# Reordering the steps of layer 0 in a two-layer attention and mixture-of-experts kernel on eight cores

## The chip, the cores and the metric

One Trainium2 chip, all 8 cores, one launch. The time is the device time in microseconds of the slowest core. The cores don't talk to each other.

## The reference, cut to what matters

x is (4, 512, 128). Two layers, each x = x + attention(norm(x)) * silu(experts(norm(x))):

```python
# layer 0 attention: 16 heads of 8, one global token in front, blocks of 64, block-causal
attn = softmax(where(blk_q >= blk_k, q @ k.T * scale, -inf)); out = (attn @ v) @ proj_w.T + proj_b
# layer 0 experts: 8 experts, top 2 by softmax of the router
gate = minimum(gu[..., :I], 7); up = clip(gu[..., I:], -7, 7)
act = (up + 1) * gate * sigmoid(1.702 * gate)
down = einsum('tei,eih->teh', act, down_proj) + down_bias   # then weighted by the router
# layer 1: 16 heads of 64 over 128 wide x with relative bias; 15 experts, top 3, and a shared one
```

## The kernel before, in words

Two cores share one batch item. In layer 0 each computes all 512 rows of it (its first key and query place is the global token), in layer 1 its own half of the queries. Matrix products whose inputs are float32 are done in three fp16 passes where accuracy needs it (`three_passes`, L111: high by high, low by high, high by low), or in float32.

Each engine has its own hand-written instruction list in `layer0` (L749): TensorE, VectorE (`dve`), ScalarE (`act`), GpSimd (`pool`) and the DMA queue of SyncE. Every list is in order; engines meet by semaphores alone. The attention's 16 heads go in four quads of 4 heads (`NG0` = 4), and a quad takes 6 steps (`ROUNDS`), so 24 steps (`STEPS`) in all. The loop variable t runs from 6 to 29, `place(t)` gives the quad and i, the step in it. A step holds work of four kinds:

- **Maxima**, one quad ahead. `tensor_maxima` (L438) makes plain score products of two heads into banks 0 and 1, once VectorE has taken the maxima of the step before (`max_taken`). `vector_maxima` (L462) reduces them; after each third step `vector_lone` (L481) folds in the lone key. When a quad's six are done, `tensor_rows` (L489) copies the query rows less their maxima through bank 2 and `scalar_rows` (L500) keeps them as fp16.
- **Scores, exponentials and PV**. `tensor_transposed` (L504) makes transposed scores of two heads in banks 2 and 3 once the exponential of the step before is done (`exp_done`), `scalar_exp` (L521) writes them to a ring of three buffers `a_pt`, and `tensor_weighted` (L530) multiplies by the values (PV) once every two steps into bank 4, three times a quad. At its end `scalar_kept` (L549) copies bank 4, `tensor_turned` (L555) transposes it and `vector_normalise` (L561) divides by the sums.
- **Units** of the experts. Expert e has two units of 128 hidden columns, 16 units in all, four a quad. `tensor_part` (L616) makes gate and up (six products of 512 columns) in banks 5 and 6; VectorE adds the bias and limits the gate (`vector_gate`, L630), ScalarE makes `up` and the tanh (L638, L647), VectorE clamps up (L654) and makes the glu (L659) in the step after the unit; GpSimd multiplies the two (`gpsimd_hidden`, L664). All gate, tanh and up buffers are rings of 3, hidden is a ring of 4.
- **Down** of an expert once both its units are hidden (`tensor_down`, L680: 16 float32 products of 128 columns in bank 7), and `vector_accumulate` (L701: four weighted additions) in the step after.

Before, in a quad, units stand at steps 0, 1, 3 and 4, down products at 1 (odd expert of the quad before) and 4, PV at 1, 3 and 5, the row copy for the next quad at the end of step 5. Each TensorE step begins with maxima(t) and scores(t - 6), then the turn, the unit, down, rows and PV. After the steps come the last turn, down 7, the transposes of z (`tensor_turn`, L786), ScalarE's copy `zts`, the projection (`tensor_out`, L793), and on VectorE the bias sum (L929) and the gated update of x (`update`, L721).

Beside these go the router's transposes and its bias product (L260, L270; quad 0 alone), the splits of gate and up weights of a later expert (L603, L607) and of layer 1's attention weights (`later`, at the steps with a unit; L1684, L1694), whose DMA ring on SyncE waits for the splits.

Of the kernel before, what the change touches and what calls it, by code (L numbers as in the profile page):

```python
# [30 lines left out]
NG0 = H // G  # L31
# [547 lines left out]
def experts0(nc, m, xh, xl, w, gu_split, cw, acc, bank, route, maxima_taken,  # L579
             scores_done):  # L580
# [12 lines left out]
    outs = [bank[:, 7, :]] * (E0 - 1) + [bank[:, 3, :]]  # L593
# [86 lines left out]
    def tensor_down(pe, e, down_loaded):  # L680
# [5 lines left out]
        if e == 0:  # L686
            down_loaded(pe)
            pe.wait_ge(route["acc_ready"], 1)
        elif e < E0 - 1:
            pe.wait_ge(s["accumulated"], e)  # L690
        else:
            scores_done(pe)
# [56 lines left out]
def layer0(nc, m, k, x, w, loaded, later, const_parts):  # L749
# [3 lines left out]
    with ExitStack() as ctx:  # L753
# [21 lines left out]
                       lambda pe: pe.wait_ge(att["max_taken"], STEPS),  # L775
                       lambda pe: pe.wait_ge(att["exp_done"], STEPS))
# [27 lines left out]
        def unit_at(t):  # L804

            quad, i = place(t)
            return 4 * quad + (0, 1, None, 2, 3, None)[i] if i % 3 < 2 and quad >= 0 else None
# [4 lines left out]
        def down_at(t):  # L812

            quad, i = place(t)
            if i == 4 and quad >= 0:
                return 2 * quad
            return 2 * quad - 1 if i == 1 and quad >= 1 else None

        def late_at(t):

            return unit_at(t)

# [7 lines left out]
        def _(pe):  # L830
# [20 lines left out]
            pe.wait_ge(g["preset"], 4)  # L851
            for t in steps:
                quad, i = place(t)
                if t < STEPS:
                    att["tensor_maxima"](pe, t)
                att["tensor_transposed"](pe, t - ROUNDS)
                if i == 0 and quad >= 1:
# [8 lines left out]
                if t == ROUNDS + 2:  # L866
                    loaded["rows"](pe)
                    route["tensor_bias"](pe)
                if down_at(t) is not None:
                    moe["tensor_down"](pe, down_at(t), loaded["down"])  # L870
                if i == ROUNDS - 1 and quad + 1 < NG0:
                    att["tensor_rows"](pe, quad + 1)
                if i % 2 == 1:
                    att["tensor_weighted"](pe, 3 * quad + i // 2)
            att["tensor_turned"](pe, NG0 - 1)
            moe["tensor_down"](pe, E0 - 1, loaded["down"])
# [5 lines left out]
        def _(dve):  # L882
# [23 lines left out]
            for t in steps:  # L906
# [11 lines left out]
                if i == 0 and quad >= 1:  # L918
                    att["vector_normalise"](dve, quad - 1)
                if t == ROUNDS + 2:  # L920
                    route["vector_acc"](dve)
                if down_at(t - 1) is not None:
                    moe["vector_accumulate"](dve, down_at(t - 1))
            moe["vector_hidden"](dve, UNITS0 - 1)
            att["vector_normalise"](dve, NG0 - 1)
            moe["vector_accumulate"](dve, E0 - 1)
            upd["vector_gate"](dve)
            dve.wait_ge(g["out_ready"], 1)
# [5 lines left out]
        def _(act):  # L934
# [20 lines left out]
            for t in steps:  # L955
                quad, i = place(t)
                att["scalar_exp"](act, t - ROUNDS)
# [855 lines left out]
```

## Time and profile before

| | us |
|---|---|
| median of 3 runs (228.22 to 248.36) | 229.75 |
| the profiled execution | 230.69 |
| its span, slowest core (4) | 228.9 |
| spans of the 8 cores | 221.5 to 228.9 |
| TensorE, VectorE busy of the span | 194.4, 173.4 |
| ScalarE, GpSimd busy of the span | 132.1, 95.6 |

The profile is of the slowest core. A quad's borders are easiest to find by the row copy (TensorE, L494), the step's by the maxima (L449). Lengths of products contain their drain, so the time from start to start tells what a group costs. PEclk is the clock that TensorE was granted, as a share of 2.4 GHz.

### The profile page before, as it was taken

Reading aid. Unit: us, or ns where it says so; the run is one execution under the profiler, and the core shown is the slowest. Engines: PE = TensorE matmul, PEld = TensorE weight load, DVE = VectorE, ACT = ScalarE, POOL = GpSimd, SP = SyncE. Lnnn points to the kernel's source line nnn. Section 1 sums busy time; section 2 is a strip of 40 time slices with the busy share of each in tenths; the row PEclk is TensorE's granted clock in tenths of the full one; section 3 lists DMA queues with packets and bytes.
Section 4 is the critical chain, followed back from the end, with each engine's and each line's share of the span. In section 5 each row is a group of like instructions: output and inputs, shape, how many; then the busy total and the mean of one; then the engine's idle time right before and its main releaser. Section 6 shows DMA issues by size and latency. Waiting matters only on the chain. (4 is left out here: it accounts for less than half of the span.)

```text
span 228.9 us, 4531 instructions; the slowest of 8 cores (221.5 to 228.9 us)
## 1 busy us (share of the span) xinstructions
PE 194.4 (85%) x1663; PEld 115.2 (50%) x1663; DVE 173.4 (76%) x411; ACT 132.1 (58%) x241; POOL 95.6 (42%) x114
## 2 busy tenths in 40 slices
PE   7399985979796797869878787939999999999991
PEld 2125111334452554545266433526777877887891
DVE  0825797658878878956786659997799999999464
ACT  4033333466765776666652045935778887887930
POOL 7650210153726454562540360430466456546720
PEclk9855555578999999988999999985999999999999
DMA  6958971001120301000000460000000000000000
GB/s 117 314 170 213 232 153 48 19 27 51 45 69 23 74 22 46 25 24 17 10 0 0 109 261 0 1 3 0 0 4 3 0 3 0 3 0 4 4 0 23
DMA packets 11589, 12.11 MB, mean 53 GB/s; under 512 B 616, under 2 KB 9624, under 8 KB 11440
## 3 DMA queue, kind: packets, MB, share of 16 engines
q1 hardware_dynamic: 11424, 11.55, 19.2%
q10 hardware_dynamic: 144, 0.28, 0.4%
q8 instruction: 13, 0.21, 0.4%
q14 instruction: 8, 0.07, 0.1%
HBM read 11.66 MB, written 0.17 MB: 52 GB/s over the span
## 5 line engine op out<-in xcount | busy, mean ns | idle before, releaser
L1139 POOL TENSOR_TENSOR a_pl<-a_p,a_ph 128x1024 f16<-128x1024 f32 (+1 forms) x16 | 33.1, 2069 | 33.4 <-ACT a_ph L1132 33.4
L669 POOL TENSOR_TENSOR e_hid<-e_th,e_up 128x512 f32<-128x512 f32 x15 | 19.6, 1304 | 20.2 <-issue 13.7
L1124 ACT ACTIVATE a_p<-bank 128x512 f32<-128x512 f32 x32 | 19.1, 598 | 14.7 <-PE bank L1112 13.9
L527 ACT ACTIVATE a_pt<-bank 128x1024 f32<-128x1024 f32 (+2 forms) x24 | 21.1, 880 | 10.2 <-PE bank L514 10.2
L1696 POOL TENSOR_TENSOR late_l<-w_late,late_h 128x256 f16<-128x256 f32 x16 | 11.4, 713 | 25.9 <-ACT late_h L1687 25.8
L1081 DVE TENSOR_REDUCE a_mx<-bank 128x1 f16<-128x512 f32 x32 | 20.5, 685 | 0.1
L474 DVE TENSOR_REDUCE a_top<-bank 128x2 f16<-128x384 f32 (+2 forms) x24 | 19.0, 823 | 1.6 <-PE bank L449 1.6
L644 ACT ACTIVATE e_up<-bank,e_upb 128x512 f32<-128x512 f32 x16 | 11.0, 687 | 12.1 <-PE bank L116 12.1
L1111 PE MATMUL bank<-a_q,a_k 128*128 128x256 f16 x64 | 17.1, 282 | 0.0
L1112 PE MATMUL bank<-a_q,a_k 128*128 128x256 f16 x64 | 17.1, 282 | 0.0
L1132 ACT ACTIVATE a_ph<-a_p 128x1024 f16<-128x1024 f32 x16 | 16.9, 1054 | 0.4
L609 POOL TENSOR_TENSOR w_gul<-w_gu,w_guh 128x512 f16<-128x512 f32 x8 | 9.2, 1156 | 17.9 <-ACT w_guh L605 17.9
L635 DVE TENSOR_SCALAR e_gate<-bank,more 128x512 f32<-128x512 f32 x16 | 11.9, 744 | 5.8 <-PE bank L116 5.7
L696 PEld LDWEIGHTS bank<-w_down,e_hid 128*128 128x128 f32 x128 | 15.5, 192 | 1.0
L696 PE MATMUL bank<-w_down,e_hid 128*128 128x128 f32 x128 | 15.6, 275 | 0.0
L113 PE MATMUL bank<-xh,w_guh 128*128 128x512 f16 x32 | 14.2, 443 | 0.8 <-DVE e_gate L635 0.8
L1071 PE MATMUL bank<-a_k,a_q 128*128 128x512 f16 x32 | 10.9, 395 | 4.4 <-DVE a_k L1062 4.4
L114 PE MATMUL bank<-xh,w_gul 128*128 128x512 f16 x32 | 14.2, 443 | 0.0
L449 PE MATMUL bank<-k,q 32*128 32x192 f16 (+3 forms) x64 | 11.0, 386 | 3.7 <-DVE a_tile L470 2.5
L116 PE MATMUL bank<-xl,w_guh 128*128 128x512 f16 x32 | 14.1, 442 | 0.0
L123 PE MATMUL bank<-idle 128*128 128x512 f16 x40 | 12.2, 459 | 2.2 <-POOL idle L977 1.3
L1162 PE MATMUL bank<-v_parts,a_pl 128*128 128x65 f16 x128 | 13.4, 193 | 0.1
(207 smaller groups left out, 551.5 us busy)
## 6 DMA issues: line engine op xcount, KB each, us to landing
han<-rb_scratch SPq DMA_DIRECT2D x3, 1024.0 KB, 10.9
w_gu<-in_gu SPq DMA_DIRECT2D x8, 256.0 KB, 5.3
w_late<-in_late SPq DMA_DIRECT2D x16, 128.0 KB, 2.1
w_e<-in_e SPq DMA_DIRECT2D x4, 512.0 KB, 8.2
w_down<-in_down SPq DMA_DIRECT2D x1, 1024.0 KB, 10.8
more<-in_more SPq DMA_DIRECT2D x1, 553.0 KB, 7.2
first<-in_first ACTq DMA_DIRECT2D x1, 269.5 KB, 3.7
x<-in_x SPq DMA_DIRECT2D x1, 256.0 KB, 4.9
```

What stands on the lines that cost most here:

```text
L113: nc.tensor.matmul(out, wh, xh, start=not begun, stop=False)
L114: nc.tensor.matmul(out, wl, xh, start=False, stop=False)
L474: ins = nc.vector.reduce_max(top[:, g % 2, i, 64 * pair:64 * pair + 64:32], smax[:, :, at:at + SEEN[i]], AXX)
L527: nc.scalar.activation(pt[:, c % 3, 2 * pair:2 * pair + 2, 0:w], st[:, :, 0:w], ACT.Exp, scale=scale).then_inc(s["exp_done"], 1)
L669: nc.gpsimd.tensor_tensor(hid[:, u % 4, :], th[:, u % 3, :], up[:, u % 3, :], ALU.mult).then_inc(s["hid_done"], 1)
L696: ins = nc.tensor.matmul(out[:, i * C:(i + 1) * C], hid[:, (2 * e + half) % 4, i * P:(i + 1) * P], w["down"][:, e, half, :], start=half == ...
L1081: nc.vector.reduce_max(mx[:, h % 2, i:i + 1], smax[:, i, :], AXX).then_inc(s["max_taken"], 1)
L1111: nc.tensor.matmul(ob, k2[:, h % 3, keys], q2[:, h % 3, :], start=True, stop=False)
L1112: ins = nc.tensor.matmul(ob, k1[:, h % 3, keys], q1[:, h % 3, :], start=False, stop=old < 0)
L1124: nc.scalar.activation(p32[:, h % 2, 2 * u:2 * u + 2, :], st[:, u, :].rearrange("p (c n) -> p c n", c=2), ACT.Exp).then_inc(s["exp_done"], 1)
L1132: nc.scalar.activation(ph[:, h % 2], p32[:, h % 2], ACT.Copy).then_inc(s["hi_ready"], 1)
L1139: nc.gpsimd.tensor_tensor(pl[:, h % 2, some], p32[:, h % 2, some], ph[:, h % 2, some], ALU.subtract).then_inc(s["lo_ready"], 1)
```

## The change

Units go to steps 0, 2, 3, 5 in quads 0 to 2, and to 0, 1, 2, 3 in quad 3; down products stay at 1 and 4, but in quad 3 stand at 1, 3 and 5, all in bank 7; PV stands at the next even step, ahead of down; maxima and scores of step t + 1 are issued at the end of step t; the row copy stands first in step 5; the turn and the normalisation go from step 0 to 1, and ScalarE's copy of the PV sums from step 5 to step 0 of the next quad, behind the tanh. On ScalarE the row copy comes right behind the exponential of step 5. At the end VectorE makes the update's gate ahead of the last normalisation, and ScalarE the update's tanh ahead of `zts`.

```diff
--- before.py
+++ after.py
@@ -576,8 +576,7 @@
             "z_ready": s["z_ready"], "exp_done": s["exp_done"], "max_taken": s["max_taken"]}
 
 
-def experts0(nc, m, xh, xl, w, gu_split, cw, acc, bank, route, maxima_taken,
-             scores_done):
+def experts0(nc, m, xh, xl, w, gu_split, cw, acc, bank, route, maxima_taken):
 
     first_spare = UNITS0 - 3
 
@@ -590,7 +589,7 @@
 
         return u - 2 if u > first_spare else u - 1
 
-    outs = [bank[:, 7, :]] * (E0 - 1) + [bank[:, 3, :]]
+    outs = [bank[:, 7, :]] * E0
     upb = m.sb("e0_upb", [P, E0, 2])
     gate = m.sb("e0_gate", [P, 3, S])
     th = m.sb("e0_th", [P, 3, S])
@@ -686,10 +685,8 @@
         if e == 0:
             down_loaded(pe)
             pe.wait_ge(route["acc_ready"], 1)
-        elif e < E0 - 1:
+        else:
             pe.wait_ge(s["accumulated"], e)
-        else:
-            scores_done(pe)
         out = outs[e]
         for i in range(NT):
             for half in range(2):
@@ -772,8 +769,7 @@
                         lambda pe: pe.wait_ge(norm["hi_ready"], 1))
         att = attention0(nc, m, k, q4, k4, v0, z0, bank, proj, g["preset"])
         moe = experts0(nc, m, xh, xl, w, loaded["gu_split"], cw, acc, bank, route,
-                       lambda pe: pe.wait_ge(att["max_taken"], STEPS),
-                       lambda pe: pe.wait_ge(att["exp_done"], STEPS))
+                       lambda pe: pe.wait_ge(att["max_taken"], STEPS))
         upd = update(nc, m, "u0", NT, x[:], s[:], acc, lambda eng: eng.wait_ge(g["s_ready"], 1),
                      lambda eng: eng.wait_ge(moe["accumulated"], E0))
         zt, proj_out = bank[:, 0, :], bank[:, 1, :].rearrange("p (t c) -> p t c", c=C)
@@ -804,7 +800,10 @@
         def unit_at(t):
 
             quad, i = place(t)
-            return 4 * quad + (0, 1, None, 2, 3, None)[i] if i % 3 < 2 and quad >= 0 else None
+            if quad < 0:
+                return None
+            slot = ((0, None, 1, 2, None, 3) if quad < NG0 - 1 else (0, 1, 2, 3, None, None))[i]
+            return None if slot is None else 4 * quad + slot
 
         def glu_at(t):
             return unit_at(t - 1) if t > ROUNDS else None
@@ -812,13 +811,20 @@
         def down_at(t):
 
             quad, i = place(t)
-            if i == 4 and quad >= 0:
-                return 2 * quad
-            return 2 * quad - 1 if i == 1 and quad >= 1 else None
+            if i == 1:
+                return 2 * quad - 1 if quad >= 1 else None
+            if quad == NG0 - 1:
+                return {3: E0 - 2, 5: E0 - 1}.get(i)
+            return 2 * quad if i == 4 and quad >= 0 else None
 
         def late_at(t):
 
             return unit_at(t)
+
+        def weighted_at(t):
+
+            quad, i = place(t)
+            return 3 * quad + i // 2 - 1 if i % 2 == 0 and t > ROUNDS else None
 
         def split_at(t):
 
@@ -849,12 +855,13 @@
             pe.wait_ge(route["lg_taken"], 1)
             att["tensor_rows"](pe, 0)
             pe.wait_ge(g["preset"], 4)
+            att["tensor_maxima"](pe, ROUNDS)
+            att["tensor_transposed"](pe, 0)
             for t in steps:
                 quad, i = place(t)
-                if t < STEPS:
-                    att["tensor_maxima"](pe, t)
-                att["tensor_transposed"](pe, t - ROUNDS)
-                if i == 0 and quad >= 1:
+                if i == ROUNDS - 1 and quad + 1 < NG0:
+                    att["tensor_rows"](pe, quad + 1)
+                if i == 1 and quad >= 1:
                     att["tensor_turned"](pe, quad - 1)
                 if unit_at(t) is not None:
                     for part in range(2):
@@ -866,14 +873,16 @@
                 if t == ROUNDS + 2:
                     loaded["rows"](pe)
                     route["tensor_bias"](pe)
+                if weighted_at(t) is not None:
+                    att["tensor_weighted"](pe, weighted_at(t))
                 if down_at(t) is not None:
                     moe["tensor_down"](pe, down_at(t), loaded["down"])
-                if i == ROUNDS - 1 and quad + 1 < NG0:
-                    att["tensor_rows"](pe, quad + 1)
-                if i % 2 == 1:
-                    att["tensor_weighted"](pe, 3 * quad + i // 2)
+                if t + 1 < STEPS:
+                    att["tensor_maxima"](pe, t + 1)
+                if t + 1 - ROUNDS < STEPS:
+                    att["tensor_transposed"](pe, t + 1 - ROUNDS)
+            att["tensor_weighted"](pe, 3 * NG0 - 1)
             att["tensor_turned"](pe, NG0 - 1)
-            moe["tensor_down"](pe, E0 - 1, loaded["down"])
             tensor_turn(pe)
             tensor_out(pe)
             keep_busy(nc, k["idle"], bank[:, 6, :], BUSY[2])
@@ -915,16 +924,17 @@
                     moe["vector_glu"](dve, glu_at(t))
                 if unit_at(t) is not None:
                     moe["vector_clamp"](dve, unit_at(t))
-                if i == 0 and quad >= 1:
+                if i == 1 and quad >= 1:
                     att["vector_normalise"](dve, quad - 1)
                 if t == ROUNDS + 2:
                     route["vector_acc"](dve)
+                if glu_at(t) == UNITS0 - 1:
+                    moe["vector_hidden"](dve, UNITS0 - 1)
                 if down_at(t - 1) is not None:
                     moe["vector_accumulate"](dve, down_at(t - 1))
-            moe["vector_hidden"](dve, UNITS0 - 1)
-            att["vector_normalise"](dve, NG0 - 1)
             moe["vector_accumulate"](dve, E0 - 1)
             upd["vector_gate"](dve)
+            att["vector_normalise"](dve, NG0 - 1)
             dve.wait_ge(g["out_ready"], 1)
             nc.vector.tensor_tensor(s[:], proj_out, w["proj0_b"].unsqueeze(1).to_broadcast(
                 [P, NT, C]), ALU.add).then_inc(g["s_ready"], 1)
@@ -955,22 +965,23 @@
             for t in steps:
                 quad, i = place(t)
                 att["scalar_exp"](act, t - ROUNDS)
+                if i == ROUNDS - 1 and quad + 1 < NG0:
+                    att["scalar_rows"](act, quad + 1)
                 if unit_at(t) is not None:
                     moe["scalar_up"](act, unit_at(t))
                     moe["scalar_tanh"](act, unit_at(t))
+                if i == 0 and quad >= 1:
+                    att["scalar_kept"](act, quad - 1)
                 if t == ROUNDS + 2:
                     route["scalar_turn"](act)
                 if split_at(t) is not None:
                     moe["scalar_split"](act, split_at(t), loaded["gu"])
                 if late_at(t) is not None:
                     later["scalar"](act, late_at(t))
-                if i == ROUNDS - 1:
-                    if quad + 1 < NG0:
-                        att["scalar_rows"](act, quad + 1)
-                    att["scalar_kept"](act, quad)
+            att["scalar_kept"](act, NG0 - 1)
+            upd["scalar"](act)
             act.wait_ge(g["zt_ready"], 1)
             nc.scalar.activation(zts[:], zt, ACT.Copy).then_inc(g["zts_ready"], 1)
-            upd["scalar"](act)
 
         @block.gpsimd
         def _(pool):
```

## Rows read from the trace of the kernel before

**Rows 1.** Span and mean granted TensorE clock of each core, the two slowest.
```profile
core 3: 227.4 us, clock 0.906
...
core 4: 228.9 us, clock 0.886
```

**Rows 2.** Busy time by stretch, core 4; columns as in its first line.
```profile
core 4: us, PE busy (x) PEld busy (x) DVE busy (x) ACT busy (x) POOL busy (x), PEclk, DMA share, GB/s
37.85:61.30 23.45, 20.48 (x136) 8.92 (x135) 16.34 (x28) 13.83 (x23) 8.35 (x9) 0.74 0.12 34
61.30:80.90 19.60, 16.21 (x157) 9.01 (x145) 16.42 (x34) 13.34 (x22) 9.74 (x11) 1.00 0.20 55
100.50:105.00 4.50, 4.07 (x25) 1.69 (x14) 0.94 (x2) 1.58 (x3) 1.68 (x2) 0.62 0.00 0
214.00:229.00 15.00, 9.90 (x141) 8.80 (x141) 7.92 (x24) 5.49 (x13) 3.68 (x3) 0.96 0.03 10
```

**Rows 3.** Timeline of TensorE, quad 2: start, length, line, count, [idle before <-releaser].
```profile
79.52 0.39 PE L494 MATMUL bank<-q,moved 128*128 128x512 f16 x1 [1.35 <-DVE a_top L485]
...
82.20 0.38 PE L113 MATMUL bank<-xh,w_guh 128*128 128x512 f16 x1
...
84.34 0.39 PE L113 MATMUL bank<-xh,w_guh 128*128 128x512 f16 x1
...
85.66 1.95 PE L696 MATMUL bank<-w_down,e_hid 128*128 128x128 f32 x16
...
87.53 1.06 PE L543 MATMUL bank<-a_pt,v 128*32 128x512 f32 x8
...
88.53 0.39 PE L449 MATMUL bank<-k,q 32*128 32x512 f16 x2
...
90.24 0.39 PE L449 MATMUL bank<-k,q 32*128 32x192 f16 x4 [1.16 <-DVE a_tile L470]
...
97.20 0.39 PE L449 MATMUL bank<-k,q 32*128 32x512 f16 x2
...
99.11 0.39 PE L494 MATMUL bank<-q,moved 128*128 128x512 f16 x1 [1.35 <-DVE a_top L485]
...
99.66 0.90 PE L543 MATMUL bank<-a_pt,v 128*32 128x257 f32 x24
```

**Rows 4.** Timeline of VectorE, quad 2.
```profile
84.42 0.43 DVE L656 TENSOR_SCALAR e_up<-e_up 128x512 f32<-128x512 f32 x1 [0.62 <-ACT e_up L644]
...
90.30 0.68 DVE L661 SCALAR_TENSOR_TENSOR e_th<-e_th,e_gate 128x512 f32<-128x512 f32 x1
...
90.90 1.12 DVE L710 SCALAR_TENSOR_TENSOR acc<-bank,cw,acc 128x128 f32<-128x128 f32 x4
...
91.94 1.28 DVE L474 TENSOR_REDUCE a_top<-bank 128x2 f16<-128x384 f32 x2
...
93.13 0.74 DVE L635 TENSOR_SCALAR e_gate<-bank,more 128x512 f32<-128x512 f32 x1
...
97.63 1.23 DVE L470 TENSOR_REDUCE a_tile<-bank 128x2 f32<-128x1024 f32 x1 [0.83 <-PE bank L449]
...
98.89 0.17 DVE L485 TENSOR_TENSOR a_top<-a_tile,a_lone 128x2 f16<-128x2 f32 x1
```

**Rows 5.** Timeline of ScalarE, quad 2, one up.
```profile
83.70 0.69 ACT L644 ACTIVATE e_up<-bank,e_upb 128x512 f32<-128x512 f32 x1 [1.13 <-PE bank L116]
```

**Rows 6.** Timeline of GpSimd, quad 2, one hidden product.
```profile
91.12 1.27 POOL L669 TENSOR_TENSOR e_hid<-e_th,e_up 128x512 f32<-128x512 f32 x1 [1.36 <-issue]
```

**Rows 7.** Timeline of TensorE, ScalarE and VectorE at the end of layer 0.
```profile
119.42 0.66 PE L558 MATMUL bank<-first,a_ot 128*128 128x128 f32 x4 [0.75 <-ACT a_ot L553]
...
122.34 0.60 ACT L972 ACTIVATE zts<-bank 128x512 f32<-128x512 f32 x1 [2.97 <-PE bank L790]
...
123.81 0.69 DVE L734 SCALAR_TENSOR_TENSOR u_th<-u_th,acc 128x512 f32<-128x512 f32 x1 [0.77 <-ACT u_th L729]
```

**Rows 8.** Timeline of TensorE, quad 0: bias product and the next row copy.
```profile
49.66 0.87 PE L273 MATMUL bank<-rows,g_cts 8*128 8x128 f32 x5 [1.46 <-ACT g_cts L268]
...
59.93 0.39 PE L494 MATMUL bank<-q,moved 128*128 128x512 f16 x1 [1.36 <-DVE a_top L485]
```

## The prediction

> **What bounds the kernel now.** I read the spans of the cores first: the slowest is core 4 with 228.9 us, the next core 3 with 227.4 [rows 1]. The profiled execution took 230.69 us, so 1.79 us lie outside the span. The median of the runs shown is 229.75, 0.94 below it.
>
> Then the busy time by stretch for core 4 [rows 2]. Quads 1 and 2 of layer 0 (61.3 to 80.9 and on to 100.5) are alike; in one of them TensorE is busy 16.21 us and VectorE 16.42 of 19.60, at granted clock 1.00, the 2.4 GHz level. Neither engine is full, so what bounds the quad is how they wait for each other. About 3.2 us a quad is all that could be won before VectorE is full. Quad 0 runs in part at 1.2 GHz (0.74 on average), and after quad 2 core 4 has a stretch at 0.62.
>
> Third, the timeline of TensorE over quad 2 [rows 3]. From one copy of the query rows (L494 at 79.52) to the next (99.11) are 19.59 us. It idles 1.16 us at 90.24 for the maxima of the step before (L470) and 1.35 us at 99.11 for the last maximum of the quad (L485). The first of these the change can fill, as the maxima are then asked for after longer work. The timelines of VectorE, ScalarE and GpSimd [rows 4 to 6] give the prices between the engines. The chain of waits is no help here: followed back from the end it stops at 126.9 us, where layer 1 begins.
>
> **Prices.** From start to start at full clock:
> - a unit (6 products of 512): 85.66 - 84.34 = 1.32; down: 1.87; PV of the widest chunk: 1.00 [rows 3];
> - maxima on TensorE to the reduction on VectorE: 97.63 - 97.20 = 0.43 [rows 3, 4];
> - the last maximum with its lone part, to TensorE's row copy: 99.11 - 97.63 = 1.48; the row copy: 0.55 [rows 3, 4];
> - unit to ScalarE's "up": 83.70 - 82.20 = 1.50; up to VectorE's clamp: 84.42 - 83.70 = 0.72 [rows 3 to 5];
> - accumulate (4 pieces) 1.04; first maxima of a pair 1.19; on VectorE a following instruction starts about 0.08 before the length of the one before is over (glu 90.30, 0.68 long, next at 90.90), so gate 0.66, glu 0.60, clamp 0.34 [rows 4];
> - glu to GpSimd's product: 91.12 - 90.30 = 0.82, and the product 1.27, with 0.06 to whoever waits: 1.33 [rows 4, 6].
>
> **The change in quads 1 and 2.** No arithmetic is added; only places in the four in-order queues change. Three edits matter.
>
> (1) Maxima and score products of step t+1 stand at the end of step t. In itself this fills the gap of 1.16: VectorE can reduce while TensorE works on the unit. But at two steps (1 and 4) they now stand behind a down product, and if that waits, VectorE gets no maxima.
>
> (2) Units move from steps 0, 1, 3, 4 to 0, 2, 3, 5; down stays at 1 and 4. VectorE does the glu of a unit one step after it, GpSimd the product after that. Before, down at step 4 needed the glu of step 2, and down at step 1 that of step 5: a full step in hand, and neither down waits ([rows 3]: down at 85.66 starts as the unit ends). Now they need the glu of step 3 and of step 0: nothing in hand but what stands ahead in the same step.
>
> (3) The row copy stands ahead of unit 3 in step 5 and not behind unit and down. It still waits for the last maximum, whose products were issued just before it, so the stall of 1.35 stays; but now the unit is behind it, and its clamp and the accumulate behind it on VectorE, ahead of the next quad's first maxima.
>
> Together they make a ring that runs through every queue. Followed from VectorE's last maximum of a quad: 1.48 to the row copy, 0.55, 1.50 to up, 0.72 to clamp, 0.34, accumulate 1.04, first maxima of the next quad 1.19, gate 0.66, glu and on to GpSimd 0.82, product 1.33, down 1.87, the maxima behind it to VectorE 0.43: sum 11.93. This is step 2's maximum. From there: 1.34 (1.26 and lone 0.08), gate 0.66, about 0.25 wait for up of the same unit (issued only after the down), clamp 0.34, accumulate 1.04, maxima 1.19, gate 0.66, 0.82, 1.33, down 1.87, 0.43: sum 9.93. The ring closes on the last maximum: 21.86 us a quad against 19.59, or 2.27 more, twice: +4.5.
>
> On TensorE I expect in it gaps of about 1.0 before maxima 1, 1.1 before the turn (ScalarE's copy of the PV sums now stands behind up and tanh in step 0), 0.4 before the odd down, 0.8 before maxima 4, 1.6 before the even down, 1.35 before the row copy: 6.2, against 3.4 now (19.60 less 16.21). Bounds: nothing of the ring can be had below VectorE's 16.42 a quad (-3.2 each, if every wait is hidden); upwards, the prices may each be 0.05 off over 23 links, +1.2.
>
> **Quad 0.** Up to its first unit nothing changes. Step 2 now has a unit ahead of the router's bias product; that product waits 1.46 today for ScalarE's copy [rows 8], and the copy now comes behind up and tanh of that unit: about 1.9 in place of 1.46, part of it at half clock. Step 4's down waits as above, 0.5 to 1.5. In exchange PV of the last chunk and the turn are pushed into quad 1, 1.3 of work. I get the next row copy at 60.3 where it is at 59.93 [rows 8]: +0.4, with -1 (clock up earlier, as on other cores) and +2 as bounds.
>
> **Quad 3.** No maxima. TensorE starts its first unit 0.55 + 1.32 + 0.5 = 2.4 after the row copy (unit 3 and the scores between). From there: unit and PV, waits of 0.6 for the first exponential and 1.3 for the copy of the PV sums, which ScalarE reaches after about six instructions of 0.6; then nearly dense: turn 0.5, units 13 to 15, down 5 and 6, PV twice, three score products: 15.7 by then; down 7 waits 0.2 for VectorE's accumulate of down 6, all in one bank now; down 1.87, PV 0.85, and 0.85 for the last copy: 19.4 to the last turn. Row copy to last turn: 21.8. Before it is 119.42 - 99.11 = 20.31 on core 4 [rows 3, 7], which holds the stretch of 4.5 us at 0.62; there some 3.4 us ran at half speed and cost 1.7 [rows 2]. So +1.5 if the slow stretch goes, +3.2 if it stays or on a core without one. Bounds: 0 to +4.
>
> **Tail.** The last down no longer stands between turn and the z transposes: turn to ScalarE's copy is 122.34 - 119.42 = 2.92 today [rows 7] and about 2.45 then, as the normalisation now waits behind the update's gate (0.69, [rows 7]): -0.45. That gate no longer delays the bias sum: -0.2. Bounds -1.2 and +0.5. The moved weight splits for layer 1 and their loads stay a step from use and queue behind nothing new on SP; the row copies of ScalarE in step 5 wait for TensorE in either order. I take these as nothing; hidden by ScalarE's idle time of 6 us a quad.
>
> **Sum.** +0.4 + 4.5 + 1.5 - 0.45 - 0.2 = +5.75: 230.69 + 5.75 = 236.4. For core 3, with no slow stretch to lose, +7.5 on 227.4 + 1.79: 236.7. Taken to the median of the runs, 235.5 to 235.8. I say 236.0.
>
> **Rivals.**
> A, the clock falls in the longer idle time. Core 4's stretch at 0.62 shows that it can. Against it: 214 to 229 us has TensorE busy 66% at 0.96 [rows 2], less busy than the 74% that I expect (16.2 of 21.9). Units (1.3 more each at half clock) and other products on the ring, if a third of quads 1 to 3 ran so: 20 us at half speed, about half of it on the ring, +5: 241.
> The Trainium skill, "TensorE: Matmul & The Clock Gate", section on a second HAM failure mode, says that frequent short idles between groups of matmuls cycling through banks can make the gate swing. Today's quads 1 and 2, with gaps of 1.16 and 1.35, don't (1.00, [rows 2]), so A gets no more than the rows give it.
>
> B, the look-ahead works. If down never waits (GpSimd's product done before TensorE comes to it: it needs VectorE to lag TensorE by over a microsecond less than my ring gives), VectorE's 16.42 is the period: -3.2 twice, -1 in quad 0, -2 in quad 3: about 222. For it: the gaps of 1.16 and 1.35 are VectorE waits, and the change aims its products there. Against: the ring has no slack at either down. It decides at the even down: no wait there, and B holds.
>
> C, the slow core has it better: clock high in quad 0 (-1) and the ring 0.5 shorter a quad: about 233, no change that can be measured.
>
> D, the ring is a push only once, since TensorE's order is elastic: a quad then stays near 19.6 and the change does next to nothing, 230.
>
> **Numbers.** Forecast 0.66 (234.4 to 239), A 0.10, C 0.12, D 0.06, B 0.06. About 2% is what can be told from no change here. Slower by over 2%: forecast and A, 0.75 with a bit off for the lower edge; within: 0.19; faster 0.06. The range leaves out B, D and most of A above 241: 232.2 to 240.5.
>
> **What would show it.** Right: row copy to row copy 21.5 to 22.3 us in quads 1 and 2 on every core; a TensorE wait for GpSimd's e_hid ahead of down, over 1 us at step 4; VectorE waiting over 1 us for L449's products behind down; 1.35 before the row copy still there. Wrong: a quad of 19.6 or less, or downs that start as they are reached; then the ring isn't closed. Granted clock under 0.9 in quads 1 to 2 would be A.

## The result, and the profile after

The changed kernel took 244.76 us (median of 4 runs), before 230.43: ratio 1.064, interval 1.052 to 1.076. It is slower, as forecast, but by 14.3 us, where the forecast of 236.0 is 5.6 above the same 230.43. One execution of each kernel (248.36 before, 255.14 after) fell in a slower state of the chip and is left out of the ratio. The profiled execution took 243.5 us with a span of 241.7 (core 7).

The stretches between the same instructions, worked out from their starts on each core, as the median over the eight cores (the range in brackets where they differ); "all held" is the experiment e14 below:

| stretch, us | before | after | forecast | all held |
|---|---|---|---|---|
| row copy 0 to 1 (quad 0) | 20.8 (20.3-23.2) | 23.85 (23.0-24.5) | 23.4 | 23.5 (22.7-24.2) |
| row copy 1 to 2 | 19.59 | 22.68 (22.12-23.72) | 21.86 | 22.13 |
| row copy 2 to 3 | 19.59 | 23.70 (23.55-23.75) | 21.86 | 22.12 |
| row copy 3 to last turn | 18.68 (core 4: 20.31) | 23.34 | 21.8 | 23.34 |
| last turn to layer 1's first statistics | 7.53 | 9.48 (9.37-9.49) | 6.9 | 6.90 |
| from there to the end | 100.9 (core 4: 102.0) | 100.7 | same | 101.0 |

The timeline of TensorE after, core 7, from row copy to row copy:

```profile
84.71 0.39 PE L494 MATMUL bank<-q,moved 128*128 128x512 f16 x1 [1.35 <-DVE a_top L485]
...
90.11 0.36 PE L449 MATMUL bank<-k,q 32*128 32x448 f16 x2 [0.70 <-DVE a_top L474]
...
91.91 0.67 PE L558 MATMUL bank<-first,a_ot 128*128 128x128 f32 x4 [0.98 <-ACT a_ot L553]
...
92.81 3.48 PE L693 MATMUL bank<-w_down,e_hid 128*128 128x128 f32 x16 [0.24 <-POOL e_hid L668]
...
96.22 0.39 PE L449 MATMUL bank<-k,q 32*128 32x512 f16 x2
...
101.66 0.36 PE L449 MATMUL bank<-k,q 32*128 32x448 f16 x2 [0.59 <-DVE a_top L474]
...
104.36 2.05 PE L693 MATMUL bank<-w_down,e_hid 128*128 128x128 f32 x16 [1.56 <-POOL e_hid L668]
...
106.35 0.39 PE L449 MATMUL bank<-k,q 32*128 32x512 f16 x2
...
108.26 0.39 PE L494 MATMUL bank<-q,moved 128*128 128x512 f16 x1 [1.35 <-DVE a_top L485]
```

The quad is 108.26 - 84.71 = 23.55 us. Against [rows 3], the gap of 1.35 before the row copy is still there; new are 0.70 before the maxima of step 1, 0.98 before the turn, 0.24 and 1.56 before the two downs (for GpSimd's e_hid), 0.59 before the maxima of step 4. The odd down takes 96.22 - 92.81 = 3.41 us, the even one 1.99 (1.87 in [rows 3]). VectorE's side of it in the quad before, two waits for the maxima products behind the downs:

```profile
73.11 1.23 DVE L470 TENSOR_REDUCE a_tile<-bank 128x2 f32<-128x1024 f32 x1 [2.54 <-PE bank L449]
...
83.23 1.23 DVE L470 TENSOR_REDUCE a_tile<-bank 128x2 f32<-128x1024 f32 x1 [1.92 <-PE bank L449]
```

The busy time in windows of 4 us, core 7, and then the same from core 3:

```profile
core 7: us, PE busy (x) PEld busy (x) DVE busy (x) ACT busy (x) POOL busy (x), PEclk, DMA share, GB/s
...
68.00:72.00 4.00, 3.33 (x15) 3.13 (x16) 2.53 (x7) 1.83 (x4) 3.62 (x3) 0.57 0.36 119
...
88.00:92.00 4.00, 2.31 (x34) 1.12 (x33) 4.00 (x10) 3.45 (x7) 2.36 (x3) 1.00 0.10 33
...
92.00:96.00 4.00, 3.76 (x19) 3.51 (x20) 1.77 (x5) 1.07 (x2) 3.06 (x3) 0.57 0.10 33
...
136.00:140.00 4.00, 4.00 (x14) 2.09 (x13) 2.07 (x3) 0.00 (x0) 0.00 (x0) 0.50 0.00 0
```

```profile
68.00:72.00 4.00, 3.75 (x28) 2.48 (x26) 2.54 (x6) 1.46 (x2) 2.64 (x3) 1.00 0.16 57
...
92.00:96.00 4.00, 4.00 (x23) 2.33 (x21) 1.44 (x3) 0.82 (x1) 0.77 (x1) 0.71 0.10 33
```

PEclk is 0.50 at the 1.2 GHz level, so 0.57 is a window almost wholly on it. On core 7 the granted clock falls to its 1.2 GHz level at the odd down in both quads, on core 3 in the second alone: its first such quad took 22.12 us, its second 23.71. Over all cores, 12 of the 16 quads 1 and 2 lost the clock, each in the odd down (3.1 to 3.6 us from start to start), and the even down held 1.98 in all. Last, the end of layer 0 on TensorE, VectorE and GpSimd, core 7:

```profile
128.00 2.02 PE L693 MATMUL bank<-w_down,e_hid 128*128 128x128 f32 x16 [1.79 <-DVE acc L707]
...
131.60 0.65 PE L558 MATMUL bank<-first,a_ot 128*128 128x128 f32 x4 [0.75 <-ACT a_ot L553]
...
133.42 1.12 PE L786 MATMUL bank<-first,z 128*128 128x128 f32 x4 [1.16 <-DVE z L566]
...
135.22 2.07 PE L792 MATMUL bank<-more,zts 128*128 128x128 f32 x8 [0.69 <-ACT zts L984]
...
137.09 3.65 PE L123 MATMUL bank<-idle 128*128 128x512 f16 x9
```

```profile
124.16 1.59 DVE L660 SCALAR_TENSOR_TENSOR e_th<-e_th,e_gate 128x512 f32<-128x512 f32 x1
...
138.86 0.69 DVE L740 TENSOR_TENSOR x<-x,u_gated 128x512 f32<-128x512 f32 x1
...
141.04 0.87 DVE L143 BATCH_NORM_STATS2 n_stats<-x 128x6 f32<-128x128 f32 x4 [1.49 <-PEq L750]
```

```profile
123.83 1.36 POOL L668 TENSOR_TENSOR e_hid<-e_th,e_up 128x512 f32<-128x512 f32 x1 [0.68 <-issue]
```

Down 7 waits 1.79 us for an accumulate. Behind the last turn everything on TensorE runs at half clock (the 8 projection products are 2.07 us long; before, at full clock, 1.16), and the nine dummy products end at 140.74, 1.2 us after x is updated (138.86 + 0.69). Layer 1 waits for them; VectorE's row has 1.49 idle for it.

### The profile page after: what moved, and what is told of

It is laid out like the page before. It is cut to its first block and busy times, and to the rows that moved or that the text cites. A ratio compares the mean times of both kernels' runs of the same rounds, so it can differ in the third digit from the quotient of the medians.

```text
span 241.7 us, 4531 instructions; the slowest of 8 cores (237.6 to 241.7 us)
## 1 busy us (share of the span) xinstructions
PE 199.6 (83%) x1663; PEld 117.6 (49%) x1663; DVE 173.6 (72%) x411; ACT 131.6 (54%) x241; POOL 97.7 (40%) x114
## 5 line engine op out<-in xcount | busy, mean ns | idle before, releaser
L693 PE MATMUL bank<-w_down,e_hid 128*128 128x128 f32 x128 | 18.7, 307 | 6.1 <-POOL e_hid L668 4.3
L693 PEld LDWEIGHTS bank<-w_down,e_hid 128*128 128x128 f32 x128 | 17.5, 219 | 9.1 <-POOL e_hid L668 7.1
L1707 POOL TENSOR_TENSOR late_l<-w_late,late_h 128x256 f16<-128x256 f32 x16 | 13.5, 847 | 8.5 <-ACT late_h L1698 8.5
L470 DVE TENSOR_REDUCE a_tile<-bank 128x2 f32<-128x1024 f32 x8 | 9.8, 1222 | 9.9 <-PE bank L449 9.8
L1122 PE MATMUL bank<-a_q,a_k 128*128 128x256 f16 x64 | 16.8, 277 | 0.0
L1123 PE MATMUL bank<-a_q,a_k 128*128 128x256 f16 x64 | 16.8, 277 | 0.0
L123 PE MATMUL bank<-idle 128*128 128x512 f16 x40 | 14.3, 523 | 1.6 <-POOL idle L988 1.3
L113 PE MATMUL bank<-xh,w_guh 128*128 128x512 f16 x32 | 13.6, 425 | 0.0
L1175 PE MATMUL bank<-v_parts,a_ph 128*128 128x64 f16 x128 | 13.4, 195 | 0.0
```

The lines of the kernel that those rows point to most:

```text
L113: nc.tensor.matmul(out, wh, xh, start=not begun, stop=False)
L693: ins = nc.tensor.matmul(out[:, i * C:(i + 1) * C], hid[:, (2 * e + half) % 4, i * P:(i + 1) * P], w["down"][:, e, half, :], start=half == ...
L1122: nc.tensor.matmul(ob, k2[:, h % 3, keys], q2[:, h % 3, :], start=True, stop=False)
L1123: ins = nc.tensor.matmul(ob, k1[:, h % 3, keys], q1[:, h % 3, :], start=False, stop=old < 0)
```

## The experiments

Ratios are to the kernel before, run on the same chip; "the ring" is the chain of the prediction. First, what closes the ring: cut it between maxima and down, give down its step back, and do the look-ahead alone.

**e1**: TensorE issues maxima and scores of the next step, then down.

```diff
-                if down_at(t) is not None:
-                    moe["tensor_down"](pe, down_at(t), loaded["down"])
                 if t + 1 < STEPS:
                     att["tensor_maxima"](pe, t + 1)
...
+                if down_at(t) is not None:
+                    moe["tensor_down"](pe, down_at(t), loaded["down"])
```

> The changed kernel with one swap on TensorE: the maxima and score products of step t+1 are issued ahead of the down product of step t, not behind it. Theory R (the ring runs through down: VectorE gets no maxima until the waiting down is over): the ring is cut at both downs, row copy to row copy falls from 22.1 to 23.7 us to 19 to 20.5, VectorE's waits of 2.5 and 1.9 us for L449 go, time 236 to 239. Rival K (the clock: the idle gaps at steps 0 and 1 drop the grant and that is most of the loss): quads stay above 22 and time above 242. Rival S (the units' new slots alone overload VectorE's order): quads stay at 21.5 or more, time above 241.

Ratio 1.083 (1.075 to 1.091), 247.9 us. The timeline of TensorE on core 3:

```profile
61.96 0.38 PE L494 MATMUL bank<-q,moved 128*128 128x512 f16 x1
...
70.63 2.05 PE L693 MATMUL bank<-w_down,e_hid 128*128 128x128 f32 x16
...
80.05 0.39 PE L449 MATMUL bank<-k,q 32*128 32x512 f16 x2 [1.45 <-DVE a_top L474]
...
80.54 2.05 PE L693 MATMUL bank<-w_down,e_hid 128*128 128x128 f32 x16
...
82.50 0.39 PE L494 MATMUL bank<-q,moved 128*128 128x512 f16 x1
```

The quad at full clock fell to 20.54 (82.50 - 61.96), just above the top of R's range (20.5), and down follows the products with no wait: the link is real. Quad 2 took 20.54 on seven of the eight cores. But the time rose. Other cores took 22.0 to 26.1 us for quad 1 at a lower clock, quad 0 took 22.8 to 26.8, and quad 3 25.0 to 25.3 where it had 23.34; why quad 3 grew I did not take apart. So R held for the ring, not for the time, and K's point, that the clock matters, showed itself.

**e2**: downs a step later in quads 0 to 2.

```diff
-            if i == 1:
+            if i == 2:
                 return 2 * quad - 1 if quad >= 1 else None
...
-            return 2 * quad if i == 4 and quad >= 0 else None
+            return 2 * quad if i == 5 and quad >= 0 else None
```

> The changed kernel with each down product one step later in quads 0 to 2 (steps 5 and 2 in place of 4 and 1; the odd one of quad 3 at 2 too), so that GpSimd's product has a step in hand again. Theory R: no wait for e_hid ahead of down, quads of 18.5 to 20, time 235 to 238. Rival K: quads above 22, time above 242. Rival S: quads stay at 21.5 or more.

Ratio 1.097 (1.091 to 1.103), 251.4 us: a miss. Quads were 21.4 to 25.8, quad 3 28.7. Down no longer waits, but at step 5 it stands behind row copy and unit, so VectorE's next maxima come after all three. That this is what made the quads long is read from the order alone; no run here separates it from the clock.

**e3**: the kernel before with the look-ahead alone (the two calls moved from the head of a step to its end, and one pair ahead of the loop).

```diff
             for t in steps:
-                if t < STEPS:
-                    att["tensor_maxima"](pe, t)
-                att["tensor_transposed"](pe, t - ROUNDS)
...
+                if t + 1 < STEPS:
+                    att["tensor_maxima"](pe, t + 1)
+                if t + 1 - ROUNDS < STEPS:
+                    att["tensor_transposed"](pe, t + 1 - ROUNDS)
```

> The kernel before with only the look-ahead: maxima and scores of step t+1 at the end of TensorE's step t, all else in its old place (units at 0, 1, 3, 4, PV at odd steps, row copy at the end of step 5). Theory R: down keeps its step in hand, so there is no ring through it; the wait of 1.16 us for a_tile (L470) goes, quads of 18.3 to 19.6, time within 2% of before or up to 3 us faster (227 to 231). Rival L (the look-ahead itself is what costs, since the products stand behind long work): quads of 21 or more, time above 235.

Ratio 0.998 (0.995 to 1.002), quads 19.59 or 19.60 on every core, the wait of 1.16 unchanged. Quad 0, whose work is as before, took 23.1 in the median of cores here and 20.8 in the profile before: in both it takes 20.3 to 20.9 on cores with a mean clock near 0.80 and 23.0 to 23.2 on cores near 0.71. The end of step t and the head of step t + 1 are the same place in TensorE's queue: nothing stands between. The look-ahead changes nothing by itself, neither the gain nor the cost that I gave it.

**e5**: units back at steps 0, 1, 3, 4 in quads 0 to 2. **e6**: the row copy back behind unit and down.

```diff
-            slot = ((0, None, 1, 2, None, 3) if quad < NG0 - 1 else (0, 1, 2, 3, None, None))[i]
+            slot = ((0, 1, None, 2, 3, None) if quad < NG0 - 1 else (0, 1, 2, 3, None, None))[i]
```

```diff
-                if i == ROUNDS - 1 and quad + 1 < NG0:
-                    att["tensor_rows"](pe, quad + 1)
...
                     moe["tensor_down"](pe, down_at(t), loaded["down"])
+                if i == ROUNDS - 1 and quad + 1 < NG0:
+                    att["tensor_rows"](pe, quad + 1)
...
-                    att["scalar_rows"](act, quad + 1)
...
                     later["scalar"](act, late_at(t))
+                if i == ROUNDS - 1 and quad + 1 < NG0:
+                    att["scalar_rows"](act, quad + 1)
```

> The changed kernel with the units of quads 0 to 2 back at steps 0, 1, 3, 4 (quad 3 and all else as changed). Theory R (the lost step between glu and down closes the ring): no wait over 0.2 us for e_hid ahead of down in quads 1 and 2, row copy to row copy 18.5 to 19.8 us where the changed kernel has 22.1 at full clock; with the clock held up too, 7 to 9 us off the changed kernel, 236 to 238, the rest being quad 3 and the tail. Rival P (the row copy and PV places are what costs): quads stay at 21 or more, time above 241.

> The changed kernel with the row copy back behind the unit of step 5 on TensorE, and behind up, tanh and split on ScalarE. Theory R: the chain from the last maximum no longer goes through row copy, unit, up and clamp before the next maxima, so the ring is shorter by 1.5 to 2.2 us: 20.0 to 20.6 a quad at full clock; the wait for e_hid ahead of the even down stays. Time 238 to 242, as the clock allows. Rival P (row copy's place means nothing, as it waits for the same maximum in either place): 22.1 at full clock, time 243 to 246.

e5: ratio 1.033 (1.027 to 1.039), 236.3 us. Quads 20.11 or 20.12 on all cores, and the even down starts as TensorE comes to it:

```profile
79.12 0.39 PE L494 MATMUL bank<-q,moved 128*128 128x512 f16 x1 [1.35 <-DVE a_top L485]
...
95.34 2.05 PE L693 MATMUL bank<-w_down,e_hid 128*128 128x128 f32 x16
...
99.23 0.39 PE L494 MATMUL bank<-q,moved 128*128 128x512 f16 x1 [1.35 <-DVE a_top L485]
```

e6: ratio 1.064 (1.058 to 1.071), 243.5 us. Quads 20.85 at full clock, the even down's wait still there, and a new one for ScalarE's copy of the rows, which now stands behind up, tanh and split:

```profile
60.41 0.39 PE L494 MATMUL bank<-q,moved 128*128 128x512 f16 x1
...
63.07 0.39 PE L514 MATMUL bank<-a_qm,k 32*128 32x512 f16 x2 [1.73 <-ACT a_qm L502]
...
77.35 2.05 PE L693 MATMUL bank<-w_down,e_hid 128*128 128x128 f32 x16 [1.55 <-POOL e_hid L668]
...
81.25 0.39 PE L494 MATMUL bank<-q,moved 128*128 128x512 f16 x1
```

The units' slots are worth 7 to 8 us of the 14.3 (8.4 by the medians, 7.1 by the ratios to the kernel before), the largest single part; it holds the clock that quads 1 and 2 no longer lose. The row copy's place is on the ring, as 22.12 to 20.85 shows, but the time gained little: quad 0 took 24.05 in the median, and three cores took 25.66 in quad 3.

**e4, e13, e14**: dummy products in TensorE's new waits, the order of the work as changed. e4 has four ahead of the turn; e13 adds three at the end of step 0 and some around the end of layer 0; e14 six ahead of the even down and seven ahead of the bias product.

```diff
                 if i == 1 and quad >= 1:
+                    pe.wait_ge(moe["accumulated"], 2 * quad - 1)
+                    keep_busy(nc, k["idle"], bank[:, 7, :], 4)
                     att["tensor_turned"](pe, quad - 1)
```

In e14, at the head of the even down (e13 has the last of these and the tail's):

```diff
+                if i == 4 and quad < NG0 - 1:
+                    pe.wait_ge(moe["accumulated"], 2 * quad)
+                    if quad == 0:
+                        pe.wait_ge(route["acc_ready"], 1)
+                    keep_busy(nc, k["idle"], bank[:, 7, :], 4 if quad == 0 else 6)
                 if down_at(t) is not None:
                     moe["tensor_down"](pe, down_at(t), loaded["down"])
+                if i == 0 and 1 <= quad:
+                    pe.wait_ge(moe["accumulated"], 2 * quad - 1)
+                    keep_busy(nc, k["idle"], bank[:, 7, :], 3 if quad < NG0 - 1 else 2)
```

> The changed kernel with four dummy products of 512 columns ahead of the turn in step 1 of quads 1 to 3, inside TensorE's wait of 0.98 us for ScalarE's copy, so that TensorE is idle less there. If the half clock of the odd down (3.1 to 3.5 us in place of 1.9) comes from idle time at steps 0 and 1: granted clock 1.00 through that down, quads 1 and 2 at 22.1 on all cores, about 2.3 us off the changed kernel's time (242 to 243). If the clock falls whatever TensorE does there: quads 23.5 as before, time unchanged or up by at most 0.5 us. The ring itself stays in both cases: no quad under 21.8.

> The changed kernel with dummy products in TensorE's waits at the end of step 0 (3), ahead of the turn (4), ahead of down 7 (6), ahead of the last turn (3) and behind it (5): the same order of work, idle time filled. Theory: what is over the ring of 22 us a quad is the clock. Then quads 1 and 2 at 22.1 on nearly all cores (23.3 to 23.7 on most without), last turn to layer 1 at 6.9 to 7.2 (9.4 to 9.5), last row copy to last turn 23.3 to 23.6, time 239 to 241, some 4 us off the changed kernel. Rival: the clock falls there in any case: 23.7 and 9.4 stay, time 244 or more.

> As e13_changed_held, with dummy products in two more waits: ahead of the even down (6, in the wait of 1.56 us) and ahead of the router's bias product in quad 0 (7, in the wait of 1.86 us). Theory (the half clock comes with the new waits, and the ring is what is left): quads 1 and 2 at 22.1 to 22.2 us on all eight cores, quad 0 under 23.5 on most, time 239 to 241.5, which leaves the rings, quad 3 and its extra work as the rest of the loss. Rival (the clock falls in the odd down whatever is filled): 23.6 on half of the cores or more in quad 2, time 243 or more.

e4: 244.8 us, ratio 1.065: no gain, though 5 of 8 cores held 22.1 in each of the two quads (4 and none after the change); four cores then took 24.6 to 24.8 in quad 3, where it had been 23.34. e13: 243.6 us; quad 1 at 22.1 on seven cores, quad 2 on three, the stretch behind the last turn 6.90 on all. The fall moved to a wait left open. In e4 and e13 the odd down took 1.98 in all 16 quads, and in 6 of the 16 in each run it was the even down, behind its wait, that went to half clock. TensorE in e13, core 1:

```profile
89.25 2.05 PE L693 MATMUL bank<-w_down,e_hid 128*128 128x128 f32 x16 [0.26 <-POOL e_hid L668]
...
99.37 3.66 PE L693 MATMUL bank<-w_down,e_hid 128*128 128x128 f32 x16 [1.55 <-POOL e_hid L668]
```

e14 fills that wait too: 239.0 us, ratio 1.044 (1.041 to 1.048), quads 22.11 to 22.13 on all eight cores. The windows of its quads, core 2:

```profile
core 2 of [0, 1, 2, 3, 4, 5, 6, 7], span 236.9 us
...
62.00:84.00 22.00, 19.63 (x157) 9.65 (x155) 16.53 (x33) 13.15 (x22) 10.84 (x10) 1.00 0.17 50
...
84.00:106.00 22.00, 19.64 (x157) 9.67 (x155) 16.53 (x33) 13.16 (x22) 10.84 (x10) 1.00 0.09 25
```

So 4.5 to 5.8 us of the loss was clock (5.8 by the medians, 4.5 by the ratios, and the stretches of the table add up to 5.1): the same work with those waits filled doesn't lose it. One wait of those filled, ahead of the bias product, was there before the change too.

**e8**: 3 dummies, not 9, behind the projection.

```diff
-BUSY = (14, 2, 9, 13, 2)
+BUSY = (14, 2, 3, 13, 2)
```

> The changed kernel with 3 dummy products on TensorE behind the projection of layer 0, not 9. In the changed kernel the 9 run at half clock on most cores and end 1.2 us after VectorE's update of x, so layer 1 waits for them. If so: last turn to layer 1's first statistics 8.2 to 8.5 us where it is 9.4 to 9.5, about 1 us off the time (243 to 244), unless layer 1 then starts at half clock, which gives it back. If the dummies do not matter: 9.4 to 9.5 stays.

244.2 us, no change: the stretch before layer 1 fell from 9.48 to 8.12, and layer 1 took 102.0 where it took 100.7. It was given back; why layer 1 took longer is not shown.

**e11**: the hidden product of unit 14 on VectorE too.

```diff
                 if glu_at(t) == UNITS0 - 1:
+                    moe["vector_hidden"](dve, UNITS0 - 2)
                     moe["vector_hidden"](dve, UNITS0 - 1)
... (down 7's waits changed to match)
-                if glu_at(t) is not None and glu_at(t) < UNITS0 - 1:
+                if glu_at(t) is not None and glu_at(t) < UNITS0 - 2:
```

> The changed kernel with the hidden product of unit 14 on VectorE too, so that GpSimd does not work beside VectorE's last glu (L660). In the changed kernel that glu takes 1.59 us and not 0.68 while GpSimd's product of unit 14 runs, and down 7 waits 1.79 us for the accumulate behind it. If GpSimd's access beside it is the cause: that glu 0.68 to 0.75 us, down 7 waits 0.8 to 1.0, last row copy to last turn 22.4 to 22.6 where it is 23.34. If the length is the instruction's own: 1.5 or more stays, and the stretch gets longer by 0.6, as VectorE has one product more.

245.6 us. VectorE's last glu and GpSimd's work around it, core 5:

```profile
126.80 0.69 DVE L660 SCALAR_TENSOR_TENSOR e_th<-e_th,e_gate 128x512 f32<-128x512 f32 x1
```

```profile
125.13 0.66 POOL L1708 TENSOR_TENSOR late_l<-w_late,late_h 128x256 f16<-128x256 f32 x1
...
127.15 0.87 POOL L1708 TENSOR_TENSOR late_l<-w_late,late_h 128x256 f16<-128x256 f32 x1 [1.35 <-ACT late_h L1699]
```

The glu fell from 1.59 to 0.69 us with GpSimd idle as it began. So the length is not its own. The stretch gained 0.3 (23.05 on the cores that kept the clock), less than the 0.8 expected: the two products on VectorE took 1.77, the first beside GpSimd's split.

**e7, e9, e10, e12**, from the kernel before: PV moved into TensorE's waits. e7 in every quad; e9 in quad 3 alone; e10 as e7 with four dummies at step 4 of quads 1 and 2; e12 as e10 with quad 0 in the old order.

```diff
-                if i == ROUNDS - 1 and quad + 1 < NG0:
-                    att["tensor_rows"](pe, quad + 1)
-                if i % 2 == 1:
-                    att["tensor_weighted"](pe, 3 * quad + i // 2)
+                if i == 2:
+                    att["tensor_weighted"](pe, 3 * quad)
+                if i == ROUNDS - 1:
+                    att["tensor_weighted"](pe, 3 * quad + 1)
+                    if quad + 1 < NG0:
+                        att["tensor_rows"](pe, quad + 1)
+                    att["tensor_weighted"](pe, 3 * quad + 2)
```

e10 and e12 add at the head of a step:

```diff
+                if i == 4 and 1 <= quad < NG0 - 1:
+                    pe.wait_ge(moe["accumulated"], 2 * quad)
+                    keep_busy(nc, k["idle"], bank[:, 7, :], 4)
                 if t < STEPS:
                     att["tensor_maxima"](pe, t)
```

> The kernel before with only PV moved on TensorE: the first PV of a quad from the end of step 1 to the end of step 2, into the wait of 1.16 us for a_tile (L470), the second from step 3 to step 5 ahead of the row copy, into the wait of 1.35 us for a_top (L485). By theory R the old order has slack at both downs, and VectorE is busy 16.4 of 19.6, so TensorE's waits can be filled: quads of 17.6 to 18.6 us, time 3 to 6 us under before (223 to 227). Rival D (the quad of 19.59 is itself a ring through VectorE and the down products that PV does not lie on): quads stay at 19.4 to 19.7, no change of time.

> The kernel before with PV moved in quad 3 alone: the first from step 1 to step 2, the second from step 3 to step 5 ahead of the third. With PV moved in every quad this stretch (last row copy to last turn) took 16.9 to 17.0 us where it takes 18.7 before, and needs no luck with the clock. If that was quad 3's own order: 16.9 to 17.1 here too, quads 1 and 2 at 19.6, time 1.2 to 1.7 us under before (0.993 to 0.995). If it came from the quads ahead: 18.7, no change.

> PV moved in every quad, with four dummy products in TensorE's wait at the start of step 4 of quads 1 and 2 (1.47 us for a_top, L474). Without them quads 1 and 2 took 18.99 us at full clock and 20.65 where the clock fell right behind that wait. If the wait's idleness is what lets it fall: 19.0 on nearly all cores, time 2 to 3 us under before. If not: 20.65 on most cores as without dummies, time equal to before.

> Quad 0 in the old order, PV moved in quads 1 to 3, and the four dummy products in the wait at step 4 of quads 1 and 2. By the stretches measured one by one: 18.99 twice (19.59 before), 16.9 to 17.0 in quad 3 (18.68), at most 0.5 given back behind the last turn: 2.4 to 2.9 us under before, ratio 0.988 to 0.992. If the stretches trade with each other or a half clock in quad 0 sets the slowest core anyway: ratio 0.995 to 1.002.

e7: ratio 1.002 (0.998 to 1.007). Quads took 18.99 where the clock held (3 of 16) and 20.65 where it fell behind a wait that had grown to 1.47; core 4:

```profile
72.70 0.36 PE L449 MATMUL bank<-k,q 32*128 32x448 f16 x2 [1.47 <-DVE a_top L474]
...
75.77 2.58 PE L696 MATMUL bank<-w_down,e_hid 128*128 128x128 f32 x16
```

```profile
74.00:76.00 2.00, 2.00 (x7) 1.02 (x6) 1.90 (x3) 0.97 (x2) 0.67 (x1) 0.50 0.45 129
```

Down took 2.51 us from start to start, not 1.87, and quad 3 took 16.96. e9: 1.002 (0.996 to 1.008); quad 3 at 17.0, but in the time nothing that its interval can tell: the stretch behind the last turn took 8.08 on six cores where it had 7.53. e10: 18.99 or 19.00 on every core in both quads, but 0.9995 (0.991 to 1.008). Quad 0 took up to 23.97 there, against 23.3 at most with its old order (before, e3, e9, e12), which is part of it; the interval is too wide to say more. e12, with quad 0 as before: 226.0 us, ratio 0.987 (0.983 to 0.991), a small gain on the kernel before, under 2% but clear of its interval. Its dummies and what is left of the wait, core 6:

```profile
71.03 1.04 PE L123 MATMUL bank<-idle 128*128 128x512 f16 x4 [0.27 <-DVE acc L710]
...
72.23 0.36 PE L449 MATMUL bank<-k,q 32*128 32x448 f16 x2 [0.17 <-DVE a_top L474]
...
74.27 1.95 PE L696 MATMUL bank<-w_down,e_hid 128*128 128x128 f32 x16
```

## Why the prediction was right or wrong

**The step that failed** is the sum's term for the clock: it had none. The time lost to it, about 5 us, and a wait of down 7 put at 0.2 that measured 1.79 are what took the time out of the range.

**The ring: right.** Forecast 21.86, measured 22.12 wherever the clock held (e14: on all cores). Every wait stood where named and at or under its size: 0.70 (forecast 1.0), 0.98 (1.1), 0.24 (0.4), 0.59 (0.8), 1.56 (1.6), 1.35 (1.35). They add up to 5.4, not 6.2; the prediction's 6.2 did not fit its own ring, since 16.2 busy and 6.2 idle make 22.4. e1, e5 and e6 undid three of the ring's links, and each shortened it at full clock (20.54, 20.11, 20.85).

**Edit (1), the look-ahead: wrong.** "In itself this fills the gap of 1.16" and the products that "now stand behind a down" are both untrue: they stood in the same place before (e3). I read the diff by step, not as a queue. The ring's sum stands, since it used the queue's order; rival B rested on the error, and its own test, the even down, went against it.

**Rival A was no rival but a part.** I weighed the clock at 0.10 by overall busy share: 66% busy at 0.96 [rows 2]. That share was no guide. After waits of 0.70, 0.98 and 0.24 TensorE fell to half clock inside the odd down, and again behind the last turn. Filling the second of them (e4) or the first two (e13) moved the fall to the even down, filling its wait too ended it (e14), so no single wait is the cause. A's price of +5 was near what was lost, its place only in part. Its sign, a clock under 0.9 in quads 1 and 2, would not have shown it: a quad of 23.55 on core 7 has a mean of 0.93, though its half clock cost 1.4 us. By stretches against the forecast: quad 1 +0.8, quad 2 +1.8, end +2.6, of which the clock is all but 0.3 a quad. The page of the Trainium skill that I had named ("TensorE: Matmul & The Clock Gate", the section on a second HAM failure mode) tells of a kernel in which frequent short idles between groups of matmuls made the gate swing; the trace agrees, with the waits of 0.70, 0.98 and 0.24. I had set it aside because quads with gaps of 1.16 and 1.35, each alone between long work, kept 1.00.

**Quad 3: a term mis-sized.** Down 7's wait was to be 0.2 and was 1.79, which is the whole of 23.34 less 21.8; TensorE reached it within 0.2 us of the forecast. It waits for the accumulate of down 6, and the diff puts VectorE's hidden product of unit 15 ahead of that, which the list of the change leaves out. The glu of unit 15 took 1.59 and the hidden product 0.98 beside GpSimd's work; I had priced the glu at 0.60, and before the change the hidden product took 0.67. By these lengths about 1.2 us of the wait comes from GpSimd working beside it, an estimate; e11 shows GpSimd's part for the glu alone, and took 0.3 off the stretch. The long glu is not new: it stands in the trace before, core 4, on VectorE and GpSimd, and could have been read there.

```profile
115.66 1.44 POOL L669 TENSOR_TENSOR e_hid<-e_th,e_up 128x512 f32<-128x512 f32 x1 [1.04 <-issue]
116.07 1.58 DVE L661 SCALAR_TENSOR_TENSOR e_th<-e_th,e_gate 128x512 f32<-128x512 f32 x1
```

**Quad 0 and the tail.** +3.05 in the median of cores, where I compared with core 4 alone, which had a lower clock in quad 0 (23.02); against that core it is +0.8, where I said +0.4. The +3.05 is in part chance, as e3's 23.1 for the old order shows. The tail's own order was right to 0.02 us (6.90 in e14), and its clock cost 2.6.

Added up for core 7, which set the time: 236.4 + 0.6 + 1.4 + 1.7 + 1.5 + 2.5 = 244.1, against 243.5 for the profiled execution. The rest lies in layer 1, 1.3 us shorter here than on core 4 before, and ahead of the first row copy, 0.6 longer.

## What to carry to other kernels

Read a reordering as queues, not as steps: write out each engine's list before and after, and see which neighbours changed. Where a producer gets one step less before its consumer on an in-order queue, follow what is queued behind the consumer until the chain closes; here its sum gave the new period to 0.3 us, with no engine full. Price the waits that a change adds a second time at half clock, and where a wait can't be removed, fill it: in e10 four dummy products were worth 1.66 us in each quad that had lost the clock in e7. Fill them all, as in e4 and e13 the clock fell at a wait left open.

## What the hardware showed that I had not expected

TensorE's clock fell after waits of about a microsecond when short ones came in a row, or one of 1.47 followed by 0.38 (e7), and stayed up when dummy products took that time (e10, e14).

A VectorE instruction on two SBUF tensors took 1.59 us when it began 0.33 us behind a GpSimd product, against 0.68 in [rows 4] for one without it. Where it began first, it kept its 0.69 and GpSimd's subtract took 1.11, not its usual 0.67; the changed kernel, core 7:

```profile
92.62 0.69 DVE L660 SCALAR_TENSOR_TENSOR e_th<-e_th,e_gate 128x512 f32<-128x512 f32 x1
92.72 1.11 POOL L1707 TENSOR_TENSOR late_l<-w_late,late_h 128x256 f16<-128x256 f32 x1
```

The Trainium skill, "VectorE: DVE Perf Modes", section on two Vector instructions with no wait between them, speaks of a second SBUF read interface that VectorE shares with GpSimd; e11's 0.69 with GpSimd idle as it began agrees.
